# Quantization maxima spread by one matmul with a fused scale, and weight and token layouts made on the host

## The edit

At each maximum the transpose, the row maximum and the second matmul are replaced by one matmul, whose stationary operand is the column of partial maxima broadcast to 128 columns and whose moving operand is the identity: every partition receives all 128 values. VectorE then multiplies by the scale factor, takes the floor of 1e-12 and the maximum in one tensor_tensor_reduce over the 128 values. At the maximum of the normed x, the product with the reciprocal deviation and its reduction are one instruction too, and the two remaining thirds of the gate weight's values stand one ahead of it and one behind.

On the host x, the context and the weights are laid out so that each partition's data is contiguous, and the loads become plain copies; the load of q_w and that of ff_w1 become one each in place of two. The transposed context ctxT is as before. The first chunk of x is issued ahead of w0.

```diff
 @block.sync
-            sp.dma_start(w0, a["L0_xattn_WT"].rearrange("(k p) e -> p k e", p=P)).then_inc(ld_w0, 16)
-            for h in range(4):
-                sp.dma_start(x[:, 4 * h:4 * h + 4, :], x_tok[:, 4 * h:4 * h + 4, :]).then_inc(ld_x[h], 16)
-                if h % 2:
-                    c = slice(N // 4 * (h - 1), N // 4 * (h + 1))
-                    sp.dma_start(ctxT[:, :, c], ctx_in[:, :, c]).then_inc(ld_ctx[h // 2], 16)
-            sp.dma_start(wg, a["L0_ffn_w_gate"].rearrange("(g p) n -> p g n", p=P)).then_inc(ld_wg, 16)
...
+            def x_load(h):
+                sp.dma_start(x[:, 4 * h:4 * h + 4, :], a["x"][:, 4 * h:4 * h + 4, :]).then_inc(ld_x[h], 16)
...
+            x_load(0)
+            sp.dma_start(w0, a["L0_xattn_WT"]).then_inc(ld_w0, 16)
+            x_load(1)
+            ctx_load(0)
+            x_load(2)
+            x_load(3)
+            ctx_load(1)
+            sp.dma_start(wg, a["L0_ffn_w_gate"]).then_inc(ld_wg, 16)
+            sp.dma_start(wud[:, 0], a["L0_ffn_w_up"]).then_inc(ld_wud, 16)
+            sp.dma_start(wud[:, 1], a["L0_ffn_w_down"]).then_inc(ld_wud, 16)
...
 @block.vector
-            def largest(width, bank_, meanwhile=lambda: None):
-
-                k = n_mx[0] = n_mx[0] + 1
-                dve.wait_ge(mx_turned, k)
-                nc.vector.tensor_reduce(gmax[0:width, :], ps[0:width, bank_, 0:P], AX.X, ALU.max).then_inc(mx_one, 1)
-                meanwhile()
+            def scale_of(dst, k, bank_, first, factor, scale):
+
                 dve.wait_ge(mx_all, k)
+                then(nc.vector.tensor_tensor_reduce(spread[:, first // P], ps[:, bank_, first:first + P], factor, scale, 1e-12,
+                                                    ALU.mult, ALU.max, dst))
+            gate_weight_value(1)
             dve.wait_ge(a_rstd2, 3)
             after()
-            then(nc.vector.tensor_tensor(amn[:], amc[:], rs[:], ALU.mult))
-            after()
-            nc.vector.tensor_reduce(pmax[:, 0:1], amn[:], AX.X, ALU.max).then_inc(mx_part, 1)
-            gate_weight_value(1)
-            largest(1, 7, lambda: gate_weight_value(2))
-            then(nc.vector.tensor_scalar(sx[:, 0:1], ps[:, 7, P:P + 1], 1.0 / QMAX, 1e-12, ALU.mult, ALU.max))
+            nc.vector.tensor_tensor_reduce(amn[:], amc[:], rs[:], 1.0, 0.0, ALU.mult, ALU.max, pmax[:, 0:1]).then_inc(mx_part, 1)
+            gate_weight_value(2)
+            scale_of(sx[:, 0:1], 1, 7, 0, ones[:], 1.0 / QMAX)
...
-            largest(1, 0)
-            then(nc.vector.tensor_scalar(sg[:, 0:1], ps[:, 0, P:P + 1], sx[:, 2:3], 1e-12, ALU.mult, ALU.max))
+            scale_of(sg[:, 0:1], 2, 0, 0, sx[:, 2:3].to_broadcast([P, P]), 1.0)
...
-            largest(2, 2)
-            then(nc.vector.tensor_tensor(ssp[:], ps[:, 2, P:P + 2], scm[:], ALU.mult))
-            after()
-            then(nc.vector.tensor_scalar(ssp[:], ssp[:], 1e-12, None, ALU.max))
+            for i in range(2):
+                scale_of(ssp[:, i:i + 1], 3, 2, i * P, scm[:, i:i + 1].to_broadcast([P, P]), 1.0)
...
-            largest(1, 7)
-            after()
-            then(nc.vector.tensor_scalar(so[:, 0:1], ps[:, 7, P:P + 1], so[:, 2:3], 1.0 / QMAX, ALU.mult, ALU.mult))
-            after()
-            then(nc.vector.tensor_scalar(so[:, 0:1], so[:, 0:1], 1e-12, None, ALU.max))
+            after()
+            scale_of(so[:, 0:1], 4, 7, 0, so[:, 2:3].to_broadcast([P, P]), 1.0 / QMAX)
...
 @block.tensor
-                nc.tensor.transpose(ps[0:width, bank_, 0:P], pmax[:, first:first + width], ident[:]).then_inc(mx_turned, 1)
-                yield
-                pe.wait_ge(mx_one, k)
-                if width == 1:
-                    mm(ps[:, bank_, P:P + 1], ones[0:1, :], gmax[0:1, :], start=True, stop=True, skip_group_check=True)\
-                        .then_inc(mx_all, 1)
...
+            def largest(k, width, column, bank_):
+
                 pe.wait_ge(mx_part, k)
+                for i in range(width):
+                    ins = mm(ps[:, bank_, i * P:(i + 1) * P], pmax[:, column + i:column + i + 1].to_broadcast([P, P]), ident[:],
+                             start=True, stop=True, skip_group_check=True)
+                ins.then_inc(mx_all, 1)
...
 host
+    def rows(w):
+        return w.reshape(-1, P, w.shape[-1]).transpose(1, 0, 2)
+    shared["L0_xattn_WT"] = rows(v["L0_xattn_W"].T)
+    for n in ("L0_ffn_w_up", "L0_ffn_w_gate"):
+        shared[n] = rows(v[n])
...
+        own = {"x": rows(xr.reshape(N, D)), "ctx": rows(cr[0]), "ctxT": cr.reshape(N, D).T}
```

More of the change, by code:

```diff
@@ L122, in gated_block_kernel @@
         amx = sb("amx", [P, 48]); pmax = sb("pmax", [P, 4])
-        gmax = sb("gmax", [2, 1])
+        spread = sb("spread", [P, 2, P])
         sx = sb("sx", [P, 4]); sg = sb("sg", [P, 4]); scm = sb("scm", [P, 2]); snum = sb("snum", [P, 2])
@@ L214, in gated_block_kernel @@
         w_turned = sem("w_turned"); w_hi = sem("w_hi"); w_lo = sem("w_lo")
-        mx_part = sem("mx_part"); mx_turned = sem("mx_turned"); mx_one = sem("mx_one"); mx_all = sem("mx_all")
+        mx_part = sem("mx_part"); mx_all = sem("mx_all")
         s_g = sem("s_g"); s_up = sem("s_up"); s_o = sem("s_o")
@@ L282, in _, with ctx_load @@
         def _(sp):
-            x_tok = a["x"].rearrange("b (t p) d -> p (b t) d", p=P)
             ctx_in = a["ctxT"].rearrange("(k p) n -> p k n", p=P)
-            sp.dma_start(w0, a["L0_xattn_WT"].rearrange("(k p) e -> p k e", p=P)).then_inc(ld_w0, 16)
-            for h in range(4):
-                sp.dma_start(x[:, 4 * h:4 * h + 4, :], x_tok[:, 4 * h:4 * h + 4, :]).then_inc(ld_x[h], 16)
-                if h % 2:
-                    c = slice(N // 4 * (h - 1), N // 4 * (h + 1))
-                    sp.dma_start(ctxT[:, :, c], ctx_in[:, :, c]).then_inc(ld_ctx[h // 2], 16)
-            sp.dma_start(wg, a["L0_ffn_w_gate"].rearrange("(g p) n -> p g n", p=P)).then_inc(ld_wg, 16)
[L293 to L297, removed]
+            def x_load(h):
+                sp.dma_start(x[:, 4 * h:4 * h + 4, :], a["x"][:, 4 * h:4 * h + 4, :]).then_inc(ld_x[h], 16)
+            def ctx_load(i):
+                c = slice(N // 2 * i, N // 2 * (i + 1))
+                sp.dma_start(ctxT[:, :, c], ctx_in[:, :, c]).then_inc(ld_ctx[i], 16)
+            x_load(0)
[8 more added lines that the diff above has]
+            sp.dma_start(wud[:, 1], a["L0_ffn_w_down"]).then_inc(ld_wud, 16)
+            sp.dma_start(w1x[:], a["L1_xattn_W"]).then_inc(ld_p, 16)
             sp.dma_start(b1x[:], a["xattn1_bT"]).then_inc(ld_p, 16)
@@ L301, in _ @@
             for dst, name in ((gw, "attn_gate_w"), (kw, "k_w"), (vw, "v_w"), (gw2, "ff_gate_w")):
-                sp.dma_start(dst[:], a["L1_ffn_" + name].rearrange("(k p) e -> p k e", p=P)).then_inc(ld_p, 16)
+                sp.dma_start(dst[:], a["L1_ffn_" + name]).then_inc(ld_p, 16)
             for dst, name in ((qb, "q_b"), (ob, "o_b"), (b2, "ff_b2")):
@@ L318, in _ @@
             sp.dma_start(keysT, a["ctxT"].rearrange("(k p) n -> p k n", p=P)[:, :, 0:S]).then_inc(ld_kv, 16)
[L319 to L327, removed]
+            sp.dma_start(kvals, a["ctx"]).then_inc(ld_kv, 16)
+            sp.dma_start(qw, a["L1_ffn_q_w"]).then_inc(ld_qo, 16)
+            sp.dma_start(ow, a["L1_ffn_o_w"]).then_inc(ld_qo, 16)
+            sp.dma_start(w1, a["L1_ffn_ff_w1"]).then_inc(ld_e, 16)
+            sp.dma_start(w2, a["L1_ffn_ff_w2"]).then_inc(ld_e, 16)
             sp.wait_ge(z_dma, 64)
@@ L434, in _ @@
                 nc.gpsimd.tensor_tensor(so_[:, rows], u[:, rows, 0:S], sgng[:, rows], ALU.mult).then_inc(o_own, 1)
-            pool.wait_ge(ld_qo, 48)
+            pool.wait_ge(ld_qo, 32)
             pool.wait_ge(o_own, 2)
@@ L459, in _ @@
                 nc.gpsimd.tensor_scalar(x[:, t, :], x[:, t, :], shift[:, t:t + 1], 1.0, ALU.add, ALU.mult).then_inc(m_inner, 1)
-            pool.wait_ge(ld_e, 48)
+            pool.wait_ge(ld_e, 32)
             pieces = [(w1h[:, k, f], w1l[:, k, f], w1[:, k, f]) for f in (slice(0, EF * FH // 2), slice(EF * FH // 2, EF * FH)) for k in range(KD)]
@@ L624, in _ @@
             a_largest(7)
-            n_mx = [0]
-            def largest(width, bank_, meanwhile=lambda: None):
-                k = n_mx[0] = n_mx[0] + 1
-                dve.wait_ge(mx_turned, k)
-                nc.vector.tensor_reduce(gmax[0:width, :], ps[0:width, bank_, 0:P], AX.X, ALU.max).then_inc(mx_one, 1)
-                meanwhile()
+            def scale_of(dst, k, bank_, first, factor, scale):
                 dve.wait_ge(mx_all, k)
+                then(nc.vector.tensor_tensor_reduce(spread[:, first // P], ps[:, bank_, first:first + P], factor, scale, 1e-12,
+                                                    ALU.mult, ALU.max, dst))
+            gate_weight_value(1)
             dve.wait_ge(a_rstd2, 3)
             after()
-            then(nc.vector.tensor_tensor(amn[:], amc[:], rs[:], ALU.mult))
-            after()
```

(60 more changed lines are left out.)

## What the kernel has to compute

```python
x = x + tanh(g_xattn[0]) * L0_xattn(layernorm(x), ctx)      # W1 part, plus a mean over ctx
x = x + tanh(g_ffn[0])   * L0_ffn(layernorm(x), w_gate, w_up, w_down)
x = x + tanh(g_xattn[1]) * L1_xattn(ctx, layernorm(x), W, b)
x = x + tanh(g_ffn[1])   * L1_ffn(layernorm(x), ...)        # 2 of 8 attention experts, 2 of 16 ffn experts

def act_qdq(x):                                             # inside L0_ffn
    scale = max(max(abs(x)) / 32767, 1e-12)                 # one maximum of the whole tensor
    return clip(round(x / scale), -32768, 32767) * scale
x = act_qdq(x)
up = act_qdq(x @ dequant(w_up).T)
gate = act_qdq(x @ dequant(w_gate).T)
gate = act_qdq(gate * fixed_qdq_u16(sigmoid(gate)))
o = act_qdq(gate * up)
return o @ dequant(w_down).T
```

## Where the time went without the edit

| what | value |
|---|---|
| time, median of 3 runs | 257.57 us (255.23 to 258.37) |
| the profiled execution's own time | 257.53 us |
| its span, on the slowest core (core 2) | 255.7 us |
| spans of the 8 cores | 249.5, 254.4, 255.7, 251.5, 252.2, 253.1, 254.7, 250.9 us |
| busy | PE 80%, VectorE 72%, ScalarE 56%, GpSimd 48% |
| chain that ended last | PE 41%, VectorE 29%, ScalarE 8%, DMA 7%, issue 6%, GpSimd 5% |
| DMA packets | 16,943 with 16.52 MB; 15,136 of them under 2 KB |
| x, four loads | 512 KB each, 11.6 us from issue to landing |
| context, two loads | 1,024 KB each, 15.9 us |
| gate weight | 768 KB, 17.6 us |

### One profiled run, no edit

How to read it: one execution, slowest core, us unless ns; L and a number is a source line. 1 busy time by engine, 2 the same in 40 slices (tenths; PEclk the granted TensorE clock), 3 DMA queues, 4 the chain that set the end, 5 groups by cost and what they waited for, 6 DMA issues and landing times.

```text
span 255.7 us, 3147 instructions; the slowest of 8 cores (249.5 to 255.7 us)
## 1 busy us (share of the span) xinstructions
PE 205.1 (80%) x1056; PEld 170.8 (67%) x1056; DVE 185.1 (72%) x395; ACT 142.7 (56%) x258; POOL 123.5 (48%) x117
## 2 busy tenths in 40 slices
PE   0759594299999999999926157498699999989994
PEld 0658383278788877888814056377577697879994
DVE  0567799789997547899999698755746275684665
ACT  2246559348798555999991796404025336056451
POOL 5166637500558006991000699500299945654341
PEclk9999898559999999999986658779869999979999
DMA  4999740000000000000069991000000220000001
GB/s 136 268 312 244 233 113 4 0 0 0 3 0 0 3 0 1 0 0 3 0 164 262 277 319 45 0 3 0 1 0 3 66 78 0 3 0 0 4 0 41
DMA packets 16943, 16.52 MB, mean 65 GB/s; under 512 B 2552, under 2 KB 15136, under 8 KB 16928
## 3 DMA queue, kind: packets, MB, share of 16 engines
q1 hardware_dynamic: 16624, 16.32, 22.1%
q10 hardware_dynamic: 304, 0.01, 0.1%
HBM read 15.28 MB, written 1.05 MB: 64 GB/s over the span
## 4 chain that ended last, share of the span: by engine, by line
PE 41%; DVE 29%; ACT 8%; DMA 7%; issue 6%; POOL 5%; SPq 2%; DVEq 0%; POOLq 0%; ACTq 0%
PE ps L1233 16%; DMA ubuf<-in_ctxT 7%; DVE gbuf L746 6%; DVE sigbuf L740 4%; ACT ps L1158 3%; PE ps L1473 3%; PE ps L1246 3%; POOL w2l L471 3%; DVE amx L722 2%; DVE sigbuf L558 2%; DVE ubuf L779 2%; PE ps L1633 2%; PE ps L1628 2%; PE ps L1629 2%; SPq L288 2%
## 5 line engine op out<-in xcount | busy, mean ns | idle before, releaser
L1233 PE MATMUL ps<-xqh,wTh 128*128 128x512 f32 x94 | 37.6, 400 | 0.0
L1233 PE MATMUL ps<-xql,wTh 128*128 128x512 f32 x94 | 36.7, 391 | 0.0
L1233 PE MATMUL ps<-xqh,wTl 128*128 128x512 f32 x94 | 36.6, 390 | 0.0
L1246 PE MATMUL ps<-ones,ident 128*128 128x128 f32 x138 | 21.1, 316 | 7.9 <-DVE amx L779 7.9
L1246 PEld LDWEIGHTS ps<-ones,ident 128*128 128x128 f32 x138 | 20.2, 229 | 8.5 <-DVE amx L779 8.0
L428 POOL TENSOR_SCALAR ubuf<-ubuf,cup 128x1536 f32<-128x1536 f32 (+2 forms) x9 | 12.4, 1403 | 26.9 <-DVE cup L772 26.9
L664 DVE TENSOR_REDUCE amx<-gbuf 128x1 f32<-128x512 f32 x24 | 15.7, 680 | 8.4 <-ACT gbuf L1075 8.3
L422 POOL TENSOR_SCALAR gbuf<-gbuf,sg 128x2048 f32<-128x2048 f32 x5 | 13.9, 2791 | 15.5 <-DVE sg L730 15.5
L987 DVE SCALAR_TENSOR_TENSOR ubuf<-ps,ubuf 128x256 f32<-128x256 f32 x32 | 13.7, 479 | 9.5 <-PE ps L1233 9.5
L1233 PEld LDWEIGHTS ps<-xql,wTh 128*128 128x128 f32 x94 | 17.6, 188 | 3.8
L1233 PEld LDWEIGHTS ps<-xqh,wTl 128*128 128x128 f32 x94 | 17.7, 188 | 3.4
(11 more groups left out here) (321 smaller groups left out, 577.3 us busy)
## 6 DMA issues: line engine op xcount, KB each, us to landing
x<-in_x SPq DMA_DIRECT2D x4, 512.0 KB, 11.6
ubuf<-in_ctxT SPq DMA_DIRECT2D x2, 1024.0 KB, 15.9
xwbuf<-in_L_ffn_ff_w SPq DMA_DIRECT2D x1, 2048.0 KB, 13.6
xwbuf<-in_L_ffn_q_w SPq DMA_DIRECT2D x2, 512.0 KB, 6.9
xwbuf<-in_L_ffn_o_w SPq DMA_DIRECT2D x1, 1024.0 KB, 11.3
gbuf<-in_L_ffn_w_gate SPq DMA_DIRECT2D x1, 768.0 KB, 17.6
ubuf<-in_L_ffn_w_up SPq DMA_DIRECT2D x1, 768.0 KB, 16.8
ubuf<-in_L_ffn_w_down SPq DMA_DIRECT2D x1, 768.0 KB, 15.4
```

Source lines behind the costliest of these rows:

```text
L1233: ins = mm(out_, w[w_], v[v_], start=start and n == 0, stop=stop and n == 2, skip_group_check=True)
L1246: mm(ps[:, bank_, 0:P], ident[:], ones[:], start=True, stop=True, skip_group_check=True)
```

## On the chip

The edit saved 1.0% of the run time.

The changed kernel takes 254.97 us (median of 20 runs, 254.11 to 257.12) where the kernel before took 258.68 us in the same runs. The ratio is 0.9896 with a 95% interval of 0.9875 to 0.9916: about 2.7 us faster, half of the 5.4 us forecast, inside the range that was given (249.0 to 255.2 us).

What follows compares the result with a forecast made beforehand. Late loads were taken to bound the opening, then a serial chain at each of four maxima. Terms 3.3 + 0.9 + 0.5 + 0.1 + 0.6 = 5.4 us, from 257.6 to 252.2 us, given as 252.0; range 249.0 to 255.2 us.

Steps and rivals of the forecast that it cites:

- 3.3 us for the opening: At the gate weight's scale, larger packets bring the slowest core near core 3's time: about 3.3 of 3.6 us.
- strongest miss: Opening loads limited by bytes, not packets: under 1 us gained there, about 255 us; within 2% was given 0.42.
- The query weight: In the opening, issuing x first should not shorten the chain through this weight, which lands later; no gain counted.
- The maxima: At four maxima, one matmul and one fused pass replace four steps, saving 0.9, 0.5, 0.1 and 0.6 us.
- the first term: First maximum: the new steps, plus a separate product and 0.60 us of weight work off its chain, save 0.9 us.
- The fourth maximum: About 0.9 us saved ahead of the last scale, but GpSimd's product delays VectorE: 0 to 1.1 us, taken as 0.6.

## Looking back

### Why the prediction was wrong

**The main cause.** The kernel is 2.7 us faster (ratio 0.9896), and most of what a core gained comes from the maxima, not from the loads. With the maxima alone changed, the mean span of a core fell by 2.1 us (standard error 0.3 us); with the layouts and the load order alone it fell by 0.5 us (0.3 us). The traces say the same: from the first maximum to the end a core took 205.0 us in the mean before, 203.2 us in the changed kernel, 203.0 us with the maxima alone and 205.4 us with the layouts alone, while the first maximum began no earlier (47.7, 47.6, 48.6 and 48.6 us). For the slowest core, which sets the kernel's time, the split is open: the two halves alone gave ratios of 0.9956 (0.9904 to 1.0009) and 0.995 (0.9899 to 1.0000), and the slowest core stood 3.2 us above the mean of the cores before and 2.3 us after, so the layouts may also have drawn the cores together.

The layouts cut the DMA packets from 16,943 to 7,183, but all eight cores together moved only 2,382 GB/s in place of 2,291 between 4 and 24 us, and the gate weight on which VectorE waits landed at 25.2 us in place of 26.0 us in the mean of the cores.

**The step that failed: 3.3 us for the opening.** The prediction took the gap between the profiled slowest core (scale of the gate weight at 27.17 us) and the earliest one (23.56 us) for what larger packets would give. The slowest core gained 0.28 us, the earliest lost 0.9 us, and the mean of the eight cores gained 0.3 us. The gap was no reserve: in three executions with the same new opening core 0 came to that scale at 25.8, 26.5 and 30.8 us. Two things stood in the step's place.

- The loads seem to be held by what the cores get together. The cores of a pair take turns; the windows of cores 6 and 7 of the changed kernel show it (columns: stretch, its length, busy time of five engines, clock, DMA share, GB/s):

```profile
10.00:14.00 4.00, 3.81 (x20) 3.04 (x18) 2.46 (x6) 1.49 (x3) 1.08 (x3) 1.00 0.99 235
...
18.00:22.00 4.00, 2.24 (x10) 2.16 (x11) 2.20 (x11) 1.72 (x7) 1.39 (x4) 0.66 1.01 406
```

```profile
10.00:14.00 4.00, 4.00 (x14) 3.17 (x15) 1.87 (x4) 1.08 (x3) 0.51 (x2) 1.00 1.02 418
...
18.00:22.00 4.00, 4.00 (x27) 3.64 (x26) 3.50 (x16) 3.68 (x12) 4.00 (x8) 1.00 0.97 281
```

  Core 6 moves 235 GB/s while core 7 moves 418, and later 406 while core 7 moves 281: sums of 653 and 687 for the pair. The Trainium skill ("HBM Reference", Specifications (TRN2)) says that two cores of a domain share its bandwidth, about 716 GB/s; the trace agrees so far that the highest sum of any pair in 4 us windows is 722 GB/s. Over the 20 us from 4 to 24 us the pairs averaged 585 to 603 GB/s. No run had a core load alone, so that the pair's memory is the limit is argued and not shown.
- The later loads ate what was freed. With one contiguous run a partition, SyncE had the up and down weights issued by 6.9 us and not by 22.6 us, and their bytes moved beside the gate weight's: when it landed, 13 of their 32 completions were in, in the mean of the cores, where it had been 10 before (18 with the layouts alone). Held back until the gate weight had landed, they let it land 2.0 us earlier (24.1 against 26.1 us, means of two and three executions). With the old layouts the same wait brought 0.9 us in one execution; the rest, about 1 us, is what the faster issue had cost.

The prediction had this end as its strongest miss, limited by bytes, at 255 us and under 1 us from the opening. Both numbers came, and it should have had the larger chance; that bytes are the reason is not shown. The time fell inside the range because the range reached down to this miss, not because the sum was right. A warning was there: the page before shows the DMA engines busy for 90% or more of a slice at 312 and at 244 GB/s alike, and the prediction quoted 268 to 312 and left the 244 out. Busy queues said nothing of packets.

**The query weight.** The prediction said that issuing x first would not shorten the chain through the query weight, which would land later. The weight did land later (9.0 for 8.0 us in the mean), and yet, with the new order and layouts together, VectorE started to centre it at 11.2 us in place of 12.3 us, as the statistics of the first chunk of x that stand ahead of it began earlier (6.3 for 9.4 us on the slowest core). On that core nothing of it reaches the first maximum, as VectorE then waits longer for the gate weight (4.43 for 2.82 us).

**The maxima: right in mechanism and near in their sum.** One matmul and one fused pass in place of four steps were forecast to save 0.9, 0.5, 0.1 and 0.6 us at the four maxima; on the profiled slowest cores they measure 0.6, 0.4, 0.2 and 1.2 us, 2.4 us for 2.1 us. That the sums lie so near is in part luck, as the first term was too large and the fourth too small. The first gave less since its matmul took 0.78 us where 0.45 us were expected. The distance from the first maximum to the last partial one fell by 1.1 us in the mean of the cores, to 108.7 us.

**The fourth maximum.** The prediction said that the scale might slip ahead of GpSimd's 2.9 us tensor_tensor, that the rounding subtractions would then wait for it, and that 0 to 1.1 us would come through. The scale slipped ahead by 0.04 us, the first subtraction stood 2.0 us longer than its 0.29 us, and 1.2 us, just above the most that was allowed for, came through to the update of x in the mean of the cores. Up to the small product in which VectorE had stood behind GpSimd, the chain became 0.5 us shorter (1.9 to 1.4 us from the last partial maximum), where 0.9 us had been forecast. With GpSimd's product started only behind the six subtractions the first of them ended 2.0 us earlier, which shows the wait. The Trainium skill ("GPSIMD Engine Reference", 1. Specifications) says that GpSimd's SBUF interfaces are shared with VectorE, with contention for two SBUF inputs or a 2-port mode; the trace agrees with 2.68 us for a 128x1 tensor_tensor before, whose two inputs are both in SBUF, and for the tensor_scalar after, with one input, it shows the wait of 2.0 us but not the mode. From the last partial maximum to the end of the kernel 0.6 us of the 1.2 us were gained.

### What to carry to other kernels

When a load is late, look at what all cores move together before blaming its packets: where the cores of a pair alternated between 240 and 410 GB/s, a faster issue and 4 KB packets brought a load forward by less than executions differ. An issuer that was slow also kept later loads away from an urgent one (22.6 us until all was issued, 6.9 us after the change); when you speed it up, try a wait in its place, and measure the end too, as the 2.0 us that the wait brought the load here were mostly gone there. A spread between cores in one execution is not a gain to be had: the slow core of one execution is not that of the next.

### What the runs showed of the hardware

- With packets of 4 KB and more in place of 1 KB for most of the bytes, eight loading cores moved 2,267, 2,323 and 2,382 GB/s together in three executions; with the 1 KB packets it was 2,253 and 2,291 GB/s in two.
- Loads on one queue complete side by side: on core 2 of the changed kernel the 16 completions of the gate weight came between 19.0 and 26.9 us, and by then 21 of the 32 of the two loads issued behind it were in.
- A VectorE tensor_scalar of 128x256 from SBUF to SBUF, 0.29 us alone, ended about 2.3 us after its start under a GpSimd tensor_tensor, while tensor_reduce, reciprocal and the fused pass out of PSUM ran beside GpSimd's tensor_scalar at their usual 0.16 to 0.29 us.
- A broadcast matmul of 128x128 in f32 took 0.50 us from start to end at the second and the fourth maximum, 0.78 us at the first; the fused pass over its 128 columns 0.29 us each time.
